# Attention with a routed expert layer: router steps moved, context split moved, and rows of a score block ordered by head and 8 tokens

**Trace summary.** One profiled execution on the slowest core, in us unless ns is written; L12 is line 12 of the kernel. 1 busy time (PEld: TensorE's weight loads), 2 busy tenths in 40 slices (PEclk: granted clock), 3 DMA queues, 4 the chain that ended last, 5 costly groups with the idle time before them and its releaser, 6 DMA issues.

```text
span 1959.4 us, 24348 instructions
## 1 busy us (share of the span) xinstructions
PE 1631.4 (83%) x8493; PEld 1272.8 (65%) x8493; DVE 963.4 (49%) x2187; ACT 872.2 (45%) x1887; POOL 707.5 (36%) x568
## 2 busy tenths in 40 slices
PE   6999997888888888888888888888888876677876
PEld 5777776767777677777777777777777753333332
DVE  3566655555555555555554555555555542232232
ACT  2333336665555555555555555555555411111111
POOL 1000005544444444444444444444444302222223
PEclk9999999999989999889998988999998887788888
DMA  7544541311111111111111111111110027999895
GB/s 271 172 156 150 182 161 71 100 35 40 44 64 40 47 45 46 57 40 40 40 44 59 40 40 40 44 64 40 35 50 32 18 101 224 284 260 298 276 302 148
DMA packets 64678, 205.74 MB, mean 105 GB/s; under 512 B 6762, under 2 KB 28548, under 8 KB 57412
## 3 DMA queue, kind: packets, MB, share of 16 engines
q1 hardware_dynamic: 54686, 184.92, 27.9%
q0 software_dynamic: 7264, 18.09, 4.1%
q10 hardware_dynamic: 2630, 1.43, 0.3%
HBM read 150.52 MB, written 53.90 MB: 104 GB/s over the span
## 4 chain that ended last, share of the span: by engine, by line
PE 33%; ACT 23%; DVE 22%; DMA 16%; issue 4%; POOLq 0%; POOL 0%; SPq 0%; ACTq 0%; DVEq 0%
PE bank L1273 27%; DMA out_rows<-ysum,si 13%; ACT prob L766 10%; DVE probTl L902 8%; ACT ctxTh L777 6%; DVE negmax L892 5%; DVE ctxTl L907 5%; ACT probTh L773 3%; ACT qpTh L795 3%; PE bank L1265 2%; DMA f_q<-in_wquery 2%; DMA xg<-n_rows,gi 1%; PE bank L1134 1%; DVE st L928 1%; DVE kvl L912 1%
## 5 line engine op out<-in xcount | busy, mean ns | idle before, releaser
L766 ACT ACTIVATE prob<-bank,negmax 128x375 f32<-128x375 f32 x448 | 256.5, 575 | 452.3 <-DVE negmax L892 452.2
L685 POOL TENSOR_TENSOR prob<-prob,rinv 128x1500 f32<-128x1500 f32 x112 | 301.0, 2687 | 401.7 <-DVE rinv L897 401.7
L907 DVE TENSOR_TENSOR ctxTl<-bank,ctxTh 128x512 fp32r<-128x512 f32 x112 | 124.1, 1108 | 369.0 <-ACT ctxTh L777 369.0
L692 POOL TENSOR_TENSOR qpTl<-qpf,qpTh 128x512 fp32r<-128x512 f32 (+1 forms) x128 | 174.5, 1368 | 298.3 <-ACT qpTh L795 298.3
L892 DVE TENSOR_REDUCE negmax<-bank 128x1 f32<-128x375 f32 x448 | 231.9, 540 | 99.2 <-PE bank L1273 99.2
L1273 PE MATMUL bank<-kvTh,qpTh 128*128 128x376 f32 x448 | 173.5, 387 | 84.4 <-ACT prob L766 75.5
L902 DVE TENSOR_TENSOR probTl<-bank,probTh 125x512 fp32r<-125x512 f32 x336 | 211.0, 684 | 25.4 <-ACT probTh L773 25.4
L1273 PE MATMUL bank<-w_oh,ctxTh 128*128 128x512 f32 x448 | 195.2, 436 | 26.6 <-DVE x L924 26.5
L1273 PE MATMUL bank<-w_ol,ctxTh 128*128 128x512 f32 x448 | 186.7, 417 | 0.0
L1273 PE MATMUL bank<-w_oh,ctxTl 128*128 128x512 f32 x448 | 185.2, 413 | 0.0
L773 ACT CAST probTh<-bank 125x512 fp32r<-125x512 f32 x336 | 173.9, 595 | 0.1
(11 more groups left out here) (150 smaller groups left out, 2874.6 us busy)
## 6 DMA issues: line engine op xcount, KB each, us to landing
w13s<-in_w SPq DMA_DIRECT2D x32, 1536.0 KB, 8.3
qp_rows<-qst SPq DMA_DIRECT2D x32, 896.0 KB, 4.2
qpf<-qp_rows SPq DMA_DIRECT2D x32, 896.0 KB, 5.1
w2s<-in_w SPq DMA_DIRECT2D x32, 768.0 KB, 10.8
f_q<-in_wquery SPq DMA_DIRECT2D x16, 544.0 KB, 3.8
n_rows<-n2w SPq DMA_DIRECT2D x28, 288.0 KB, 2.1
xs<-in_x SPq DMA_DIRECT2D x32, 224.0 KB, 4.3
x<-in_x SPq DMA_DIRECT2D x28, 256.0 KB, 2.6
```

What stands on the lines that cost most here:

```text
L685: nc.gpsimd.tensor_tensor(prob[n % 2][:, :, :], prob[n % 2][:, :, :], rinv[:, n % 2, :].rearrange("s (h l) -> s h l", l=1).broadcast_to([P ...
L692: last = nc.gpsimd.tensor_tensor(qpTl[n % 2][:, c].rearrange("p (q h) -> p q h", h=H), by_token(qpf[b % 2], q, w), qpTh[n % 2][:, c].bitca ...
L766: nc.scalar.activation(prob[n % 2][:, j, :], banks[bank][:, 0:L], ACT.Exp, bias=negmax[:, n % 2, j:j + 1], accum_out=rsum[:, n % 2, j:j + ...
L907: nc.vector.tensor_tensor(ctx_place(ctxTl, n), banks[bank][:, :].rearrange("p (q h) -> p q h", h=H), ctx_place([t[:, :, :].bitcast(F32) fo ...
```

**Old kernel.**

| what | value |
| --- | --- |
| median of three runs | 1960.15 us (1955.96 to 1968.39) |
| profiled execution | 1961.23 us, span 1959.4 us |
| TensorE busy over the span | 1631.4 us (83%), mean granted clock 0.917 |
| VectorE, ScalarE, GpSimd busy | 963.4, 872.2, 707.5 us |
| 400 to 1400 us: normalisations on GpSimd | 86, so 11.6 us a unit |
| 800 to 1000 us: TensorE, VectorE, ScalarE busy | 170.23, 105.63, 111.71 us, granted clock 0.91 |
| TensorE waits for ScalarE's `prob`, 400 to 1400 us | 41 times |
| output matmuls wait for the residual add, 400 to 1400 us | 18.2 us, 15 times |
| VectorE remainder of the context, of the probabilities | mean 1108 ns, 684 ns |
| score matmuls of 376 columns, `kvTl` | mean 352 ns |

**Task.**

```python
x = x + cross_attention(layernorm(x), ctx)
x = x + experts(layernorm(x))
# cross_attention, with the head weights folded together:
kv = rope(ctx)                                   # (32, 375, 128)
scores = q_folded @ kv.T                         # per head, no other scale
attn = softmax(scores)
out = sum_over_heads((attn @ kv) @ w_kc_kv @ Wo) # width 512
# experts: 64 of width 192, 8 chosen per token, at most 64 tokens each
probs = softmax(n @ router.T); wts, idx = top_k(probs, 8); wts /= wts.sum()
y[e] = (silu(n_e @ w1[e].T) * (n_e @ v1[e].T)) @ w2[e]
```

**Change tried.** A router step for a block of tokens now runs later in the list (logits at the third score block of its unit, the choice of experts and the counts in the units after). The turned keys go to a score bank. The context's copy and remainder become a step of their own, `ctxsplit`, which stands behind the last exponent and the normalisation of the unit. The 128 rows of a score block are ordered (head, 8 tokens), where they were (token, head), so the copies to and from them go in runs of 8 elements.

```diff
--- before.py
+++ after.py
@@ -71,24 +71,23 @@
 
 
     s = []
-    for t in range(NU + 9):
+    for t in range(NU + 10):
 
         def block_at(lag):
             k, r = divmod(t - lag, UB)
             return k if r == 0 and 0 <= k < TB else None
 
         keys = [i for i in range(1, B) if first_unit(i) - 2 == t]
-        summed, normed, routed, ended = (block_at(lag) for lag in (9, 10, 11, 12))
+        summed, normed, judged, routed, ended = (block_at(lag) for lag in (9, 10, 11, 12, 13))
         k, quarter = divmod(t - 6, UB)
         s += [("rope", i) for i in keys]
         for j in range(BLK):
             if t < NU:
                 s += [("scores", (t, j)), ("exp", (t, j))]
-            if j == 0:
-                if routed is not None:
-                    s.append(("logits", routed))
-                if ended is not None:
-                    s += [("count", b) for b in range(B) if (S * b + S - 1) // P == ended]
+            if j == 1 and ended is not None:
+                s += [("count", b) for b in range(B) if (S * b + S - 1) // P == ended]
+            if j == 2 and judged is not None:
+                s.append(("logits", judged))
             if j == 1 and t + 1 < NU:
                 s.append(("qsplit", t + 1))
             if j == 2 and normed is not None:
@@ -97,10 +96,12 @@
                 s.append(("out", (k, quarter * BLK + j)))
             if j == 2 and 0 <= t - 2 < NU:
                 s.append(("ctx", t - 2))
-            if j == 2 and routed is not None:
+            if j == 1 and routed is not None:
                 s.append(("route", routed))
             if j == 3 and t < NU:
                 s += [("rinv", t), ("norm", t)]
+            if j == 3 and 0 <= t - 2 < NU:
+                s.append(("ctxsplit", t - 2))
         if summed is not None:
             s.append(("ln2a", summed))
         if 0 <= t - 1 < NU:
@@ -190,8 +191,10 @@
                     put((kind, n, j), n % 2 * 2 + j)
             elif kind == "tr":
                 put((kind, *n), t_bank())
-            elif kind in ("kvtr", "n2tr") and loop:
+            elif kind == "n2tr":
                 put((kind, n, 0), ACC)
+            elif kind == "kvtr" and loop:
+                put((kind, n, 0), s_bank())
             elif kind in ("kvtr", "ntr", "fb"):
                 put((kind, n, 0), t_bank())
             elif kind == "ctx":
@@ -492,13 +495,17 @@
 
             return g - 1 if region == "pbody" else 0
 
-        def by_token(t, at, w):
-
-            return t[:, :, at:at + w].rearrange("p h q -> p q h")
-
         def ctx_place(t, n):
 
-            return by_token(t[n // UB % 2], n % UB * UT, UT)
+            return t[n // UB % 2][:, :, n % UB * UT:(n % UB + 1) * UT].rearrange("p h (j q) -> p j h q", j=BLK)
+
+        def by_block(t):
+
+            return t.rearrange("p (j h q) -> p j h q", h=H, q=UT // BLK)
+
+        def blocks(t, at, w):
+
+            return t[:, :, at:at + w].rearrange("p h (j q) -> p j h q", q=UT // BLK)
 
         def of_pair(p, m):
 
@@ -689,10 +696,8 @@
                     pool.wait_ge(q_upper, n + 1)
                     for b, at, q, w in pieces(n):
                         c = slice(at * H, (at + w) * H)
-                        last = nc.gpsimd.tensor_tensor(qpTl[n % 2][:, c].rearrange("p (q h) -> p q h", h=H),
-                                                       by_token(qpf[b % 2], q, w),
-                                                       qpTh[n % 2][:, c].bitcast(F32).rearrange("p (q h) -> p q h", h=H),
-                                                       ALU.subtract)
+                        last = nc.gpsimd.tensor_tensor(by_block(qpTl[n % 2][:, c]), blocks(qpf[b % 2], q, w),
+                                                       by_block(qpTh[n % 2][:, c].bitcast(F32)), ALU.subtract)
                     last.then_inc(q_split, 1)
                 elif kind == "count":
                     bank, m = plan.use(region, 0, kind, n)
@@ -771,10 +776,10 @@
                     bank, m = plan.use(region, turn(region, g), "tr", n, j)
                     act.wait_ge(ready[bank], m + 1)
                     nc.scalar.copy(probTh[:, j, :], banks[bank][0:LP, :]).then_inc(prob_upper, 1)
-                elif kind == "ctx":
+                elif kind == "ctxsplit":
                     bank, m = plan.use(region, turn(region, g), "ctx", n)
                     act.wait_ge(ready[bank], m + 1)
-                    nc.scalar.copy(ctx_place(ctxTh, n), banks[bank][:, :].rearrange("p (q h) -> p q h", h=H)
+                    nc.scalar.copy(ctx_place(ctxTh, n), by_block(banks[bank][:, :])
                                    ).then_inc(ctx_upper, 1)
                 elif kind == "kvsplit":
                     act.wait_ge(rope_done, n + 1)
@@ -792,8 +797,7 @@
                 elif kind == "qsplit":
                     for b, at, q, w in pieces(n):
                         act.wait_ge(qp_in[b % 2], (b // 2 + 1) * 16)
-                        last = nc.scalar.copy(qpTh[n % 2][:, at * H:(at + w) * H].rearrange("p (q h) -> p q h", h=H),
-                                              by_token(qpf[b % 2], q, w))
+                        last = nc.scalar.copy(by_block(qpTh[n % 2][:, at * H:(at + w) * H]), blocks(qpf[b % 2], q, w))
                     last.then_inc(q_upper, 1)
                 elif kind == "wkr":
                     act.wait_ge(wkr_in, 16)
@@ -901,10 +905,10 @@
                     dve.wait_ge(prob_upper, (n) * LB + j + 1)
                     nc.vector.tensor_tensor(probTl[:, j, :], banks[bank][0:LP, :],
                                             probTh[:, j, :].bitcast(F32), ALU.subtract).then_inc(free[bank], 1)
-                elif kind == "ctx":
+                elif kind == "ctxsplit":
                     bank, m = plan.use(region, turn(region, g), "ctx", n)
                     dve.wait_ge(ctx_upper, n + 1)
-                    nc.vector.tensor_tensor(ctx_place(ctxTl, n), banks[bank][:, :].rearrange("p (q h) -> p q h", h=H),
+                    nc.vector.tensor_tensor(ctx_place(ctxTl, n), by_block(banks[bank][:, :]),
                                             ctx_place([t[:, :, :].bitcast(F32) for t in ctxTh], n), ALU.subtract
                                             ).then_inc(free[bank], 1)
                 elif kind == "kvsplit":
```

**Forecast.** TensorE and its waits were taken to bound the attention loop. Some 75 us of waits plus 30 us of clock made 105 per 1000 us, 137 us over the loop: 1960 - 137 = 1823 us, range 1750 to 1890 us.

**Outcome.** Change in run time: -11.8%.

The changed kernel takes 1728.91 us, the median of four runs (1726.66 to 1740.58), against 1962.99 us before in the same comparison. The ratio is 0.8819, with a 95% interval of 0.8777 to 0.8862.

What follows compares the result with a forecast made beforehand.

Steps and rivals of the forecast that it cites:

- What bounds the loop: Attention loop: TensorE, busy about 850 of each 1000 us, and its waits bound it, not ScalarE (55% busy) or VectorE (53%).
- the exponents' wait: Score blocks in the attention loop: their 62.5 us per 1000 us of waiting for exponents should give back about 35 us.
- no term of its own: Copies with scattered elements, twice a unit on ScalarE: 1079 ns should come near 595 ns, shortening chains without a separate gain.
- The waits at the router copy and the keys: Attention loop: logits waiting 27.7 us and turned keys 14.7 us for the router copy; both go, about 40 us per 1000.
- The output matmuls' wait for the residual add: Output steps in the attention loop: about 10 us per 1000 us come back from their wait for the residual add.
- The wait of the router rows for the context remainder: Transposed rows in the attention loop: their 15.4 us wait for the context remainder may grow by 10 us per 1000.
- The clock: TensorE in the loop: half the lost clock returns, 0.93 to 0.965, so 850 us of work shrink by about 30 us.
- The bounds of the loop: The attention loop was taken to run from about 210 to 1515 us, a length of 1305 us.
- The other side: Later context split delays evictions; TensorE waits about 1 us more per unit, giving about 2030 us; chance of slower 0.04.

**Why the prediction was wrong: right in direction, too small by 97 us.**

**What bounds the loop.** The prediction said that TensorE and its waits bound the loop, and that ScalarE and VectorE, busy 55% and 53%, did not. The first half is true but says little; the second half was the error: with the row order alone changed, the context copy and its remainder done twice, 1.28 us more a unit, cost 163 us. The page of before gave a warning: the chain that ended last lay 23% on ScalarE and 22% on VectorE against 33% on TensorE, and the context copy was 6% and its remainder 5% of the span, 215 us of 1959. It was no price. With the context copy and remainder put back ahead of the last exponent in the changed kernel, ScalarE and VectorE hold 39% of that chain instead of 16%, and the time is the same (ratio 0.8796 against 0.8819, within the intervals).

**The main cause is the short context copy and remainder.** In every unit ScalarE's context copy and VectorE's remainder stood between the context matmuls and the last maximum and exponent. In the trace of before:

```profile
933.39 1.07 ACT L777 CAST ctxTh<-bank 128x512 fp32r<-128x512 f32 x1
...
934.49 1.14 DVE L907 TENSOR_TENSOR ctxTl<-bank,ctxTh 128x512 fp32r<-128x512 f32 x1 [2.99 <-ACT ctxTh L777]
935.56 0.52 DVE L892 TENSOR_REDUCE negmax<-bank 128x1 f32<-128x375 f32 x1
```

With single elements scattered they took 1079 and 1108 ns. With the order (head, 8 tokens) they run in strings of 8 elements and take 576 and 692 ns. The prediction counted this shortening only inside the 35 us that the exponents' wait was to give back, and called it "no term of its own"; that is the step that failed first. With the row order alone changed, the kernel takes 1813.9 us, 155 us less than before, which is two thirds of the whole gain of 234 us. With the context pair then done twice it takes 1977.2 us, so all of that gain goes; with the query copy done twice it takes 1847.7 us. As the doubled pair is 1.28 us longer and the old one only 0.91 us, an estimate from these runs, which takes the cost to be in proportion to the length, gives the pair 163 x 0.91 / 1.28, about 115 of the 155 us, and the query copy about 34 x 0.45 / 0.56, or 27 us. Some 13 us are left; GpSimd's subtraction for the queries, which also got shorter, was not tried by itself.

The share of the row order hangs on what is there already: put back in the changed kernel, it costs about 102 us (1838.9 us), and the three moves (router steps, context split, keys' bank), made without it, give the other 130 us. So it is worth 155 us when made first and 102 us when made last, and the moves 130 us and about 73 us.

**The waits at the router copy and the keys, about 40 of 1000 us.** They did go, as forecast, from 42.4 us in 1000 to none. But with short copies no single move is needed for it: the router steps can be put back for 0.3% of the time, and the logits then wait 2.4 us in 800. The prediction added up waits as if each were one part's to remove. On top of the short copies the three moves together give about 73 us (1813.9 us to 1728.9 us, by their ratios 0.9190 and 0.8819), but each undone alone costs 7 us or less, which lies within the intervals. With the router steps and the split both put back the kernel takes 1794.3 us, 55 us by its ratio, and the logits wait 18.4 us in 800 for the router copy. The likely reading, which no run takes apart further, is that either of them spares TensorE the wait for the router copy, the one by asking later and the other by having the exponents, and so the copy behind them, ready earlier. What the keys' bank gives on top of the row order, 0.9190 against 0.9098, is at the edge of the intervals.

**The exponents' wait, 62.5 us falling by 35.** It fell by more, from 49.9 to 16.4 us in 800 us, while about 22% more units went through. The prediction put this down to moving the pair behind the exponents first of all; with the copies short and the pair put back ahead of them, the score blocks wait 18.2 us in 800, so the place counts for little once the pair is short.

**The output matmuls' wait for the residual add** was to give 10 of its 18.2 us in 1000. From 400 to 1200 us none of it is left after the change, and none with the row order alone either.

**The wait of the router rows for the context remainder** was to grow by 10 us in 1000; it stayed at 0.6 to 0.7 us a block, since the copy and the remainder are 0.50 and 0.42 us shorter and make up for the later start. With the long copies in the new order of steps it did grow, to 28.2 us in 800, from 12.0 before.

**The clock, 30 us in 1000.** The mechanism was right and the size too small: half of the lost clock was to come back, and nearly all did, from 0.93 to just under 1.00 in the loop. Added up over stretches of 1 us, TensorE's clock was at its lower level, 1.2 GHz, for about 119 of the 800 us from 400 to 1200 us before and for about 7 us after. That is 0.87 us of full speed lost in a unit before and 0.04 after. TensorE's busy time fell by 0.86 us a unit, 96 us over the loop, against about 39 us forecast; its idle time fell by 1.18 us a unit, 132 us, against 98. So the loop gained 90 us more than forecast, of which about 57 lie in the busy time, nearly all of it the clock's, and about 34 are waits. Before, the clock was 0.50, or 1.2 GHz, from 902 to 908 us, behind a gap of 2.45 us. After, no wait of TensorE between 400 and 1200 us was longer than 1.4 us, and the clock still fell twice, once from about 637 to 640 us, behind waits of 0.83 and 1.42 us close together at the matmuls that count the tokens of each expert.

**The bounds of the loop** were given as 210 to 1515 us and are 300 to 1568 us. The length is 3% off, which moved the sum by 4 us.

**The other side,** evictions delayed behind the split and 1 us more of waiting in each unit, did not come. With long copies the split's place does make TensorE wait for the remainder, 44 us in 800, and even so the kernel with all three moves and long copies is 130 us faster than before.

What stays open: how the moves share their 130 us when the copies are long. The router steps alone give 87 us of it (1887.5 us), with the clock at 0.96; the split's move and the keys' bank alone were not tried there. Nor was the context pair made short by itself, with the query copy long, so its 115 us rest on the run that made it longer.

**What to carry to other kernels.**

Look at the chain that ended last besides the busy shares: it points to copies which stand in every unit between two stages. Its shares are no prices, so do such a copy twice and see what that costs: here 1.28 us more a unit cost 163 us over 112 units, on engines busy half the time, and the layout was worth fixing before any order of steps. When several parts of a change remove the same wait, undoing each alone can show nothing; undo them in pairs, or make one alone. Count a wait twice when it is long enough that the granted clock is low behind it, once for the gap and once for the slow matmuls after it.

**What the runs showed of the hardware that was not expected.**

The length of a copy hangs on how its elements lie. A copy of 128x512 from PSUM on ScalarE took 1079 ns when it wrote single elements 512 bytes apart and 576 ns in runs of 8 elements; a VectorE subtraction that read one operand and wrote its result likewise took 1108 and 692 ns. Runs of 8, which are 32 bytes, are as fast as the copy in plain order (609 ns). The query copy, which reads scattered elements of SBUF and writes in order, gained as much, 1010 to 562 ns; GpSimd's subtraction on both orders gained less, 1368 to 1146 ns. The Trainium skill says under "SBUF — State Buffer", in "Door 1: The DMA port swizzle", that consecutive accesses within the same 16 bytes of SBUF run at full bandwidth and that stepping to a new such line each time costs; the traces agree for single elements and runs of 8, and no run here tries a run between them.

Also unexpected was how few gaps it took to lower the clock: with the row order alone, gaps of 2.1 to 2.9 us, one every 40 us or so, with low clock behind 18 of 20, made most of what brought the mean from 1.00 to 0.95. The length of a gap alone does not settle it. In the kernel before, the clock stayed at 1.00 behind a gap of 2.14 us at 920.77 us; with the row order alone it fell to 1.2 GHz behind one of 2.12 us at 606.03 us and behind one of 1.62 us at 590.79 us. What decides between them stays open.
